# The first of two depthwise convolutions as three f16 products of high and low halves instead of one fp32 product, with the evacuations shared by two engines

**Profile.** The page is one execution under the profiler, slowest core; times in us unless marked ns, Lnnn a source line. Parts: engine busy times, 40 slices in busy tenths (PEclk is TensorE's granted clock), DMA queues, the critical chain, the costliest instruction groups (busy, mean ns, idle before and its releaser), DMA issues.

```text
span 4555.3 us, 119878 instructions
## 1 busy us (share of the span) xinstructions
PE 3886.2 (85%) x42978; PEld 3716.9 (82%) x42978; DVE 3443.2 (76%) x4865; ACT 1879.6 (41%) x4652; POOL 2539.8 (56%) x919
## 2 busy tenths in 40 slices
PE   0000489999999999999999999999999999999986
PEld 0000389999999999999999999999999999999985
DVE  8999677777777777777777777777777777777773
ACT  0000144544444454444444444444444444444432
POOL 1000386666666666666666666666666666666640
PEclk9999999999999999999999999999999999999998
DMA  9999336766666666666776666666766667666766
GB/s 398 428 428 428 139 90 143 167 159 162 152 162 157 159 154 162 161 160 152 165 165 157 161 154 166 158 158 151 165 158 158 153 164 165 157 162 152 163 144 155
DMA packets 667137, 830.25 MB, mean 182 GB/s; under 512 B 75600, under 2 KB 641584, under 8 KB 641872
## 3 DMA queue, kind: packets, MB, share of 16 engines
q1 hardware_dynamic: 666224, 820.69, 68.4%
q10 hardware_dynamic: 224, 0.70, 0.0%
HBM read 430.40 MB, written 202.03 MB: 139 GB/s over the span
## 4 chain that ended last, share of the span: by engine, by line
PE 72%; SPq 8%; DMA 3%; issue 3%; DVE 1%; ACT 1%; DVEq 0%; ACTq 0%
PE p L780 40%; PE p L822 24%; PE pt L790 6%; SPq L483 4%; DMA halo_top<-tile_lo 2%; DMA xt<-in_x_dram 2%; SPq L498 1%; PE pw L770 1%; SPq L475 1%; SPq L495 1%; ACT xt L535 0%; ACT tile_hi L558 0%; DVE tile_lo L711 0%; SPq L469 0%; DVE x1row L641 0%
## 5 line engine op out<-in xcount | busy, mean ns | idle before, releaser
L611 POOL TENSOR_TENSOR band<-mask,wrow 128x1548 f32<-128x1548 f32 x768 | 2461.1, 3206 | 1349.3 <-PE p L780 1330.0
L780 PE MATMUL p<-xt,band 128*128 128x127 f32 (+1 forms) x18432 | 2248.9, 279 | 15.4 <-ACT xt L535 8.3
L780 PEld LDWEIGHTS p<-xt,band 128*128 128x128 f32 x18432 | 2120.3, 192 | 23.1 <-ACT xt L535 11.9
L711 DVE TENSOR_TENSOR tile_lo<-pt,tile_hi 128x512 f16<-128x512 f32 x768 | 510.1, 687 | 804.1 <-ACT tile_hi L558 737.7
L822 PE MATMUL p<-taps_hi,tile_hi 128*128 128x192 f16 (+2 forms) x4224 | 1023.9, 247 | 84.8 <-DMA halo_top<-tile_lo 74.0
L535 ACT ACTIVATE xt<-xt,negmean 128x128 f32<-128x128 f32 x3072 | 937.2, 391 | 360.4 <-DMA xt<-in_x_dram 360.4
L558 ACT ACTIVATE tile_hi<-pt 128x512 f16<-128x512 f32 x768 | 444.4, 591 | 1431.3 <-PE pt L790 1430.9
L822 PE MATMUL p<-taps_lo,tile_hi 128*128 128x192 f16 (+2 forms) x4224 | 1020.4, 246 | 0.0
L822 PE MATMUL p<-taps_hi,tile_lo 128*128 128x192 f16 (+2 forms) x4224 | 982.4, 245 | 0.0
L650 DVE STREAM_TRANSPOSE strip<-x1row 128x1024 f32<-128x1024 f32 x384 | 877.2, 2284 | 0.0
L822 PE MATMUL p<-taps_bottom,halo_bottom 96*128 96x48 f16 (+2 forms) x4224 | 741.6, 186 | 0.0
(11 more groups left out here) (109 smaller groups left out, 1253.1 us busy)
## 6 DMA issues: line engine op xcount, KB each, us to landing
piece<-in_x_dram SPq DMA_DIRECT2D x96, 2048.0 KB, 22.1
xt<-in_x_dram SPq DMA_DIRECT2D x384, 512.0 KB, 5.2
out_dram<-strip SPq DMA_DIRECT2D x384, 512.0 KB, 7.3
halo_bottom<-tile_hi SPq DMA_DIRECT2D x768, 80.0 KB, 2.2
halo_top<-tile_hi SPq DMA_DIRECT2D x768, 80.0 KB, 2.1
halo_bottom<-tile_lo SPq DMA_DIRECT2D x384, 80.0 KB, 2.1
halo_top<-tile_lo SPq DMA_DIRECT2D x384, 80.0 KB, 2.1
taps_hi<-padded_taps SPq DMA_DIRECT2D x96, 124.0 KB
```

Of the source, the lines that this page charges most:

```text
L611: nc.gpsimd.tensor_tensor(band0[q % 2][:].rearrange("p n (a j) -> p n a j", j=K0), t["mask0"][:].rearrange("p (a j) -> p a j", j=K0).unsqu ...
L711: dve.tensor_tensor(tile_lo[:, tiles_of(f), 0:H], pt[f % 2][:], tile_hi[:, tiles_of(f), 0:H], ALU.subtract).then_inc(lo_done, 1)
L780: ins = nc.tensor.matmul(p0[q % 2][:, b, a:e], band0[q % 2][:, b * K0 + dx, 0:H], image[:, a + dx - 1:e + dx - 1], start=k == 0, stop=k == 2)
```

**Old kernel.**

| | before |
|---|---|
| median of 3 runs (lowest to highest) | 4560.57 us (4559.28 to 4564.36) |
| the profiled execution | 4557.05 us, span 4555.3 us |
| TensorE (PE) busy, share of the span | 3886.2 us, 85% |
| VectorE (DVE) busy | 3443.2 us, 76% |
| GpSimd (POOL) busy | 2539.8 us, 56% |
| ScalarE (ACT) busy | 1879.6 us, 41% |
| granted TensorE clock | 0.992 |
| chain that ended last | PE 72% of the span (conv0 40%, conv1 24%, turn 6%) |
| POOL, one band of a quad (L611) x768 | 2461.1 us, 3206 ns each |
| DVE, one evacuation of conv0 (L641) x768 | 565.9 us, 737 ns each |
| DVE, one transpose to strips (L650) x384 | 877.2 us, 2284 ns each |
| ACT, centring of one sample (L535) x3072 | 937.2 us, 391 ns each |
| DMA of a quarter of a unit's images (xt) x384 | 512.0 KB, 5.2 us to landing |

**Computes.**

```python
def _gn(v, G=32, eps=1e-5):
    g = v.reshape(B_, G, C_ // G, H_, W_)
    m = jnp.mean(g, axis=(2, 3, 4), keepdims=True)
    s = jnp.var(g, axis=(2, 3, 4), keepdims=True)
    return ((g - m) / jnp.sqrt(s + eps)).reshape(v.shape)

def _dynamic_weight(x, w1, gamma, beta, running_mean, running_var, w2, b2):
    pooled = jnp.mean(x, axis=(2, 3))
    h1 = pooled @ w1.T
    h1 = (h1 - running_mean) * jax.lax.rsqrt(running_var + BN_EPS) * gamma + beta
    h1 = jax.nn.sigmoid(h1)
    wdyn = h1 @ w2.T + b2
    return wdyn.reshape(x.shape[0], DIM, K, K)

# layer 0: 3x3 depthwise with the sample's own taps, plus a bias for each channel
x = x + _L0_conv_ref(_gn(x), w1, gamma, beta, running_mean, running_var, w2, b2, bias)
# layer 1: 9x9 depthwise with kern[c], padding 'SAME'
x = x + _L1_conv_ref(_gn(x), diff_metric)
```

**Modification.**

- `conv0` becomes, for each sample and column shift, three f16 matmuls that add up in PSUM: high taps by high image, high taps by low image, low taps by high image. These are 36 matmuls of a quad instead of 12 in fp32.
- ScalarE no longer only centres the image: it scales and shifts it by the group's own values (`scale_x`) and makes the high half (`high_x`); VectorE subtracts to make the low half (`low_x`). The images have two fp32 buffers instead of four, and four of each half; a load waits for the low half two quarters back.
- The taps are held as pairs of f16 words in 4 bytes. GpSimd multiplies the pairs, read as fp32, with the mask of zeros and ones, so the band has the same bytes and size as before, and TensorE reads the high or low words of it with a step of two.
- Odd quads are evacuated by ScalarE in four instructions, even ones by VectorE in one; both scale back and add mean and bias (`level`).
- Tables of the groups go to DRAM in the statistics block and are loaded for each group in the main block (three small loads); the statistics block has some more small steps, which bound the taps for the f16 range.

The core of the diff (constants, declarations of semaphores and part of the statistics block are left out):

```diff
+        dve.wait_ge(consts_loaded, 16 * 12)
+        dve.tensor_reduce(most["up"][:], w2rot[:], AX.X, ALU.max)
+        link(dve.tensor_reduce(most["down"][:], w2rot[:], AX.X, ALU.min))
+        link(dve.tensor_scalar(most["down"][:], most["down"][:], -1.0, None, ALU.mult))
+        link(dve.tensor_tensor(most["up"][:], most["up"][:], most["down"][:], ALU.max))
...
+
+        dve.tensor_scalar(tables[:, 0, :], s["rs"][:], SX, None, ALU.mult)
+        link(dve.tensor_tensor(s["t1"][:], s["gmean"][:], s["rs"][:], ALU.mult))
+        dve.tensor_scalar(tables[:, 1, :], s["t1"][:], -SX, None, ALU.mult)
+        dve.tensor_copy(tables[:, 2, :], s["gmean"][:]).then_inc(tables_ready, 1)
...
+        dve.wait_ge(psum_ready, 4)
+        link(dve.tensor_copy(limit["bound"][:], pbound[:, 0:1]))
+        fog = first_of_group[:].unsqueeze(2).broadcast_to([C, G, B])
+        dve.tensor_tensor(wide[:], fog, s["t2"][:].unsqueeze(1).broadcast_to([C, G, B]), ALU.mult).then_inc(to_psum, 1)
+        link(dve.tensor_scalar(t["unscale"][:], limit["bound"][:], 1.0 / (SX * W0_MAX), None, ALU.mult))
+        link(dve.reciprocal(limit["r"][:], limit["bound"][:]))
...
-        link(dve.tensor_scalar(hid, hid, bnvec[:, 6:7], None, ALU.add))
+        dve.scalar_tensor_tensor(hidden[:], pw[0:C, :].rearrange("p (g b) -> p g b", b=B), most["identity"][:, 0:1],
+                                 s["hm"][:].unsqueeze(1).broadcast_to([C, G, B]), ALU.mult, ALU.add).then_inc(tables_ready, 1)
...
-    xt = [sb(f"xt{k}", [H, XB, W]) for k in range(XCHUNKS)]
-    band0 = [sb(f"band0_{i}", [H, QB * K0, W0]) for i in range(2)]
+    xt = [sb(f"xt{i}", [H, XB, W]) for i in range(XT)]
+    x_hi = [sb(f"x_hi{k}", [H, XB, W], F16) for k in range(XCHUNKS)]
+    x_lo = [sb(f"x_lo{k}", [H, XB, W], F16) for k in range(XCHUNKS)]
+    band0 = [sb(f"band0_{i}", [H, QB * K0, W0, 2], F16) for i in range(2)]
     wmix = sb("wmix", [C, B * K0 * K0])
-    wrow = [sb(f"wrow{i}", [H, B * K0 * K0]) for i in range(2)]
+    wrow = [sb(f"wrow{i}", [H, B * K0 * K0, 2], F16) for i in range(2)]
+    HI, LO = 1, 0
+    table = [sb(f"table{i}", [H, TABLES, B]) for i in range(2)]
+    hidden = [sb(f"hidden{i}", [C, B]) for i in range(2)]
+    w2 = [sb(f"w2_{i}", [C, GC * K0 * K0]) for i in range(2)]
+    level = [sb(f"level{i}", [H, B]) for i in range(2)]
...
         def load(v, k):
-            need(sp, conv0_quad, QUADS * (v.u - 1) + XB // QB * (k + 1))
+            need(sp, x_low, XCHUNKS * v.u + k + 1 - XT)
             src = d["x_rows"][bass.ds(v.u, 1), :, XB * k:XB * (k + 1), :]
-            sp.dma_start(xt[k][:], src.rearrange("a h b w -> h (a b) w")).then_inc(x_loaded[k], 16)
+            sp.dma_start(xt[k % XT][:], src.rearrange("a h b w -> h (a b) w")).then_inc(x_loaded[k % XT], 16)
...
+        def load_tables(v):
+            need(sp, evac0_even, QUADS // 2 * GC * (v.group - 1))
+            need(sp, evac0_odd, QUADS // 2 * GC * (v.group - 1))
+            row = d["tables"][bass.ds(GC * v.group, 1), :]
+            sp.dma_start(table[v.gslot][:].rearrange("p i b -> p (i b)"),
+                         bass.AP(row.tensor, row.offset, [[0, H], [1, TABLES * B]],
+                                 runtime_checks=row.runtime_checks)).then_inc(table_in[v.gslot], 16)
+            sp.dma_start(w2[v.gslot][:], d["w2rot"][:, bass.ds(GC * K0 * K0 * v.group, GC * K0 * K0)]
+                         ).then_inc(hidden_in[v.gslot], 16)
+            sp.dma_start(hidden[v.gslot][:], d["hidden"][bass.ds(v.group, 1), :, :].rearrange("a c b -> (a c) b")
+                         ).then_inc(hidden_in[v.gslot], 16)
 
         def store(v):
             need(sp, evac1_done, BANKS * (v.u + 1))
...
 
         def step(turn, j):
             a, n, o = Unit(turn, j), Unit(turn, j + 1), Unit(turn, j + 6)
-            b = Unit(turn, j - 1)
+            b, w = Unit(turn, j - 1), Unit(turn, j + 5)
+            if o.real and o.c == 0:
+                load_tables(o)
             if n.real:
                 load_taps(n)
+            if w.real:
+                load(w, 3)
             if a.real:
                 halo_copies(a, 2)
                 halo_copies(a, 3)
...
                 store(b)
             if o.real:
                 load(o, 0)
-                load(o, 1)
             if n.real:
                 halo_copies(n, 0)
             if o.real:
-                load(o, 2)
+                load(o, 1)
             if n.real:
                 halo_copies(n, 1)
             if o.real:
-                load(o, 3)
+                load(o, 2)
 
         units(sp, step)
         store(Unit(TURNS - 1, LOOP - 1))
...
     @block.scalar
     def _(act):
 
-        def centre(v, k):
-            need(act, x_loaded[k], 16 * (v.u + 1))
-            for b in range(XB):
-                ins = nc.scalar.activation(xt[k][:, b, :], xt[k][:, b, :], ACT.Identity,
-                                           bias=t["negmean"][:, bass.ds(B * v.group + XB * k + b, 1)])
-            ins.then_inc(centred, 1)
+        def scale_x(v, k):
+            need(act, x_loaded[k % XT], 16 * (XCHUNKS // XT * v.u + k // XT + 1))
+            need(act, table_in[v.gslot], 16 * (v.turn + 1))
+            x = xt[k % XT]
+            for i in range(XB):
+                b = XB * k + i
+                ins = nc.scalar.activation(x[:, i, :], x[:, i, :], ACT.Identity, bias=table[v.gslot][:, 1, b:b + 1],
+                                           scale=table[v.gslot][:, 0, b:b + 1])
+            ins.then_inc(scaled, 1)
+
+        def high_x(v, k):
+            need(act, scaled, XCHUNKS * v.u + k + 1)
+            need(act, conv0_quad, QUADS * (v.u - 1) + XB // QB * (k + 1))
+            nc.scalar.activation(x_hi[k][:], xt[k % XT][:], ACT.Copy).then_inc(x_high, 1)
+
+
+        def evac0(v, q):
+            need(act, conv0_quad, QUADS * v.u + q + 1)
+            if q == 1:
+                need(act, level_set, v.u + 1)
+                need(act, stripped, XCHUNKS * (v.u - 1))
+            for i in range(QB):
+                b = QB * q + i
+                ins = nc.scalar.activation(x1row[v.slot][:, b, :], p0[q % 2][:, i, :], ACT.Identity,
+                                           bias=level[v.slot][:, b:b + 1], scale=t["unscale"][:, 0:1])
+            ins.then_inc(evac0_odd, 1)
 
         def root(v):
             need(act, vare_ready, v.group + 1)
...
             if a.real:
                 pair(a, 4, a)
             if w.real:
-                centre(w, 2)
+                high_x(w, 1)
+                scale_x(w, 2)
             if a.real:
                 for k in (6, 7):
                     high(a, k)
+            if w.real:
+                high_x(w, 2)
+                evac0(w, 1)
             if n.real:
                 if j % GC == GC - 1:
                     root(n)
                 normalise(n, 0)
                 normalise(n, 1)
+            if w.real:
+                scale_x(w, 3)
+                evac0(w, 3)
+            if n.real:
                 pair(n, 0, n)
             if w.real:
-                centre(w, 3)
+                high_x(w, 3)
             if o.real:
-                centre(o, 0)
+                scale_x(o, 0)
+            if w.real:
+                evac0(w, 5)
             if n.real:
                 pair(n, 2, n)
             if o.real:
-                centre(o, 1)
+                high_x(o, 0)
+                scale_x(o, 1)
+            if w.real:
+                evac0(w, 7)
 
         units(act, step)
 
...
         def mix(v):
             need(pool, taps0_ready, v.u)
             shape = [C, B, K0 * K0]
-            w2c = t["w2rot"][:, bass.ds(K0 * K0 * v.u, K0 * K0)]
-            hid = t["hidden"][:].rearrange("k g b -> k (g b)")[:, bass.ds(B * v.group, B)]
+            need(pool, hidden_in[v.gslot], 32 * (v.turn + 1))
+            w2c = w2[v.gslot][:, K0 * K0 * v.c:K0 * K0 * (v.c + 1)]
+            hid = hidden[v.gslot][:]
             nc.gpsimd.tensor_tensor(wmix[:].rearrange("k (b r) -> k b r", b=B),
                                     w2c.unsqueeze(1).broadcast_to(shape),
                                     hid.unsqueeze(2).broadcast_to(shape), ALU.mult).then_inc(mixed, 1)
...
             need(pool, conv0_quad, QUADS * v.u + q - 1)
             n = QB * K0
             shape = [H, n, P0, K0]
-            taps = wrow[v.slot][:, q * n * K0:(q + 1) * n * K0].rearrange("p (n j) -> p n j", j=K0)
-            nc.gpsimd.tensor_tensor(band0[q % 2][:].rearrange("p n (a j) -> p n a j", j=K0),
+            both = wrow[v.slot][:].rearrange("p n t -> p (n t)").bitcast(F32)
+            taps = both[:, q * n * K0:(q + 1) * n * K0].rearrange("p (n j) -> p n j", j=K0)
+            band = band0[q % 2][:].rearrange("p n h t -> p (n h t)").bitcast(F32)
+            nc.gpsimd.tensor_tensor(band.rearrange("p (n a j) -> p n a j", n=n, j=K0),
                                     t["mask0"][:].rearrange("p (a j) -> p a j", j=K0).unsqueeze(1).broadcast_to(shape),
```

(99 more changed lines are left out.)

20 lines of the change are left out of this document (10 added, 10 removed).

**Effect.** New time over old: 1.1332, so slower.

The changed kernel takes 5166.81 us (median of 4 runs, 5163.01 to 5178.22) against 4560.34 us: ratio 1.1332, 95% interval 1.1313 to 1.1352, so 606 us slower.

What follows compares the result with a forecast made beforehand. VectorE was to bound the kernel: 37.5 us plus 1.5 us of waits, 39.0 us a unit instead of 40.3, 125 us less over 96 units, some 8 us back; 4440 us, between 4220 and 4680 us 8 times in 10.

Steps and rivals of the forecast that it cites:

- The direction: Whole kernel: faster by over 0.2% at 0.70, within 0.2% at 0.04, slower at 0.26.
- waiting of 1.5 us: Main-block unit: in-order engines, two PSUM buffers and an x load ahead of the halo copies add 1.5 us of waits.
- TensorE alone: 35.3 us: Conv0 quads: 0.62 us less for each of 8 quads, so TensorE alone would need 35.3 us a unit.
- 0.06 forecast: Conv0 on TensorE: an f16 matmul of 128 columns takes about 0.06 us, a quad of 36 takes 2.16 us.
- VectorE: 37.5 us: VectorE in a unit: 32.7 us of work plus 4.8 us of low halves waiting for GpSimd, so 37.5 us.
- forecast 1.2 us: VectorE's low halves: each of four, 1024 elements, takes about 1.2 us itself.
- 1.2 us forecast: VectorE's low halves: each waits 1.2 us for GpSimd, busy three quarters of the time; 4.8 us a unit.
- gave both together 0.5 us: VectorE in a unit: the added work for the taps and the level takes 0.5 us.
- VectorE as the limit: Main-block unit: VectorE takes over from TensorE as the limit, at 37.5 us against 35.3 us.
- The forecast's own slow case: Low halves meet bands nearly every time, wait 3 us each: VectorE 44.7 us a unit, kernel about 4980 us.

**Why the prediction was wrong.**

**The main cause.** The kernel became slower because a round of waits through the program order of the DMA issue queue, ScalarE and VectorE now paces it, at 47.3 us a unit where TensorE had set 40.3 us. No engine is full: TensorE was busy 37.9 us of the 47.4 us and VectorE 39.4 us. The round is: first load of the next image, scaling on ScalarE, an evacuation and the high halves of transposed tiles behind it, their low halves on VectorE, halo copies, the taps, the second halo copies, the stores, and the next first load. In one unit read before the change it had slack: the queue stood 3.0 us for TensorE, so the round by itself was about 37 us (an estimate: 40.1 less 3.0). After the change the queue stood for VectorE instead, 16.1 us a unit against 2.6 us. Two new holds show in the unit read. The halo copies left 9.39 us after the taps instead of 3.96 us, partly because the fourth load of an image now stands ahead of them and waits for a low half on VectorE (about 2.5 us), partly because the low tiles come later. And 2.4 us more pass from the first load to the copies behind it, where the scaling takes 486 ns instead of 391 ns a sample and an evacuation of 1.5 us stands between it and the high halves.

Runs of the changed kernel with another order of issues show it for more than half of the loss. With only the stores put behind that first load it took 4957.81 us, 200 of the 606 us less. With a third image buffer (and three buffers instead of four for each kind of half) it took 5083.65 us, 74 us less, and with the first load moved ahead of the second halo copies and the stores as well 4828.16 us, 339 us less. ScalarE's wait for loads fell from 453 to 56 us of the span in the last of these. The split between the two holds is read from one unit; the third buffer alone took away most of the load's wait for a low half and gave back only 74 us, as the queue then stood for the low tiles.

**The direction, and the step that failed: waiting of 1.5 us.** The forecast took the longest engine, VectorE, at 37.5 us a unit and added 1.5 us for waits that in-order engines and the load ahead of the halo copies would bring. VectorE was busy 39.4 us and stood 8.0 us in each unit. The forecast named the right place in the queue and took its 1.5 us from no row. The trace of the kernel before held the round that had to be priced. In the unit read its last halo copy for the next step's first bank was issued by 2023.9 us, landed some 2.1 us later, and the next step's head came at 2027.4 us, 1.4 us after it; the queue stood 3.0 us until it issued the fourth load at 2026.89 us (1.8 to 3.0 us in four other units). Behind that came taps, twelve halo copies and four stores, from 2027.6 us to the next load at 2045.3 us, with no gap above 0.4 us. So a saving of 5 us a unit on TensorE could not be collected in full even with nothing added to the round, and whatever is added past some 3 us of slack lengthens the unit. This reckoning comes from the trace; no run tested it alone.

**TensorE alone: 35.3 us.** The size of a matmul was right: 0.055 to 0.06 us apart, against 0.06 forecast, and a band read with a step of two words did not slow the weight loads. But TensorE was busy 37.9 us. One reason shows in the trace: its clock fell behind two long stalls in the unit read. The windows view of the changed kernel (length, busy times, and the granted clock after POOL's):

```profile
2022.00:2024.00 2.00, 0.27 (x3) 0.03 (x1) 2.00 (x5) 2.00 (x6) 1.61 (x1) 1.00 0.41 102
2024.00:2026.00 2.00, 0.00 (x0) 0.00 (x0) 2.00 (x1) 2.00 (x7) 2.00 (x2) 1.00 0.52 127
2026.00:2028.00 2.00, 1.12 (x8) 0.92 (x9) 2.00 (x3) 2.00 (x5) 2.00 (x1) 0.57 0.10 24
2028.00:2030.00 2.00, 2.00 (x25) 1.68 (x23) 2.00 (x2) 1.99 (x3) 1.73 (x1) 0.57 0.83 240
2030.00:2032.00 2.00, 1.90 (x34) 1.72 (x31) 2.00 (x4) 0.00 (x0) 0.02 (x1) 1.00 0.76 154
...
2044.00:2046.00 2.00, 2.00 (x26) 1.68 (x24) 0.00 (x0) 0.50 (x2) 0.00 (x0) 0.50 0.38 90
```

TensorE stood from about 2022.3 to 2026.9 us, and the clock fell from 1.00 to 0.57 on average over the next 4 us; after the second such stall, about 2038.3 to 2043 us, it was 0.50, which is 1.2 instead of 2.4 GHz. Two 256-column matmuls of that stretch:

```profile
2028.18 0.40 PE L950 MATMUL p<-taps_hi,tile_hi 128*128 128x256 f16 x1
2028.38 0.41 PE L950 MATMUL p<-taps_lo,tile_hi 128*128 128x256 f16 x1
```

They start 0.20 us apart; in the kernel before such matmuls start 0.12 us apart. The Trainium skill, "TensorE: Matmul & The Clock Gate", section "Part 1: The HAM clock gate", describes a gate that slows the array after idle stretches, and this trace agrees (1.00, then 0.57 and 0.50). How much a lower clock gives back shows in the kernel with a single product in place of three, 12 matmuls a quad instead of 36. Its TensorE busy time fell by 688 us instead of 1014 us, at a mean clock of 0.79 instead of 0.91. It took 5308.69 us, 145 us more than with all three products. Why it took longer stays open: the clock is one candidate, and the other is that VectorE's one-element multiplications met two bands in a row and took 142 us more (5783 ns instead of 1330 ns each). No run held either fixed.

**VectorE: 37.5 us.** It was busy 39.4 us. The low half's own length was right (least 1201 ns, forecast 1.2 us), and its wait for GpSimd nearly: 2180 ns on average, so 1.0 us of waiting, against 1.2 us forecast. That wait was reckoned from GpSimd being busy three quarters of the time, which the trace before does not show: it was busy 387 of 600 us, 65%, and 58% after, so the near hit of the 1.2 us is in part luck. Under-sized was the small end: the step that makes `level` (mean plus bias of each sample, 32 elements) took 2514 ns in the median and 229 ns at least, so it waits for the band as well, though it has one tensor input; and the taps' halves took 478 and 487 ns where one copy had taken 447 ns. The forecast gave both together 0.5 us, and they took 3.0 us more than before. The Trainium skill, "SBUF — State Buffer", section "Who interferes with whom", says that a VectorE instruction with two SBUF inputs contends with a GpSimd instruction that reads SBUF, as does `tensor_scalar` in its two-port modes, where whichever issues first blocks the other for its whole length. Both groups agree with that here, and the band's mean of 3343 ns, which fell to 3209 ns where the subtractions were replaced by statistics, shows the other side.

**VectorE as the limit.** This too did not hold. Replacing the four subtractions by statistics of the same length, which leaves the image's low halves out of the result and takes the port waits away, took 134 us off the changed kernel (5023.6 us) and 44 us off the one with the early load and the third buffer (4781.04 us against 4828.16 us). VectorE's busy time fell by 250 and 194 us there, and a limit would have given all of that. Putting ScalarE's evacuations, some 3 us a unit, on VectorE too cost 17 us (5184.51 us), within the noise, instead of 280 us. The forecast's own slow case, low halves waiting 3 us each, so VectorE at 44.7 us and 4980 us in all, priced a loss by the port; these waits were 1.0 us each, and taking them away gave back 134 of the 606 us.

**What stays open.** With the load early and three image buffers the kernel is still 5.9% above the one before, 43.9 us a unit. Of this the low halves' port waits are 44 us in all. Giving ScalarE's evacuations to VectorE does not help: it took 4894.06 us, 68 us more. As that edit also loads VectorE, it does not show that the evacuation on ScalarE costs nothing. The rest, some 220 us, was not split further. TensorE still stands there for halo copies (187 us of waits between 1000 and 4700 us) and for low tiles, and its clock is 0.93, but no run isolated one of these.

**What to carry to other kernels.**

Before a change shortens the busiest engine, follow one instruction of the slowest in-order queue round to its next turn in the trace, the DMA issue queue included: what it stands for the busiest engine is the most that can be collected (3.0 us of 40.1 us here), and anything put in front of a queued item first uses up that slack and then lengthens the period. Price a load that is placed ahead of others by what it waits for, not by its transfer. And when TensorE starts to stand idle, part of the saved work can come back as slower work: here 688 us came off its busy time where 1014 us were taken out, at a mean clock of 0.79.

**What was not expected of the hardware.**

- Taking matmuls away made the kernel slower: 5308.69 us with 12 matmuls a quad, 5166.81 us with 36, at mean granted clocks of 0.79 and 0.91. The cause was not isolated.
- A one-element VectorE multiplication of two SBUF operands took 6.43 us beside two GpSimd bands run back to back, and 0.16 us at least.
- A `tensor_scalar` of 32 elements in SBUF took 2514 ns in the median beside a GpSimd band of 3.2 us, and 229 ns at least.
- f16 weights read with a step of two f16 words were loaded as fast as contiguous ones: load records of 98 ns in the median against 96 to 98 ns, and matmuls of 128 columns 0.055 us apart.
